# Attention scores of even and odd heads in one group per tile, and a new order of calls on four engines

## What was changed

`scores(e, t, hp)`, one group for each tile and head kind, gives way to `scores_near(e)` and `scores_far(e)`, each with the groups of both head kinds: the two mask matmuls first, then for each k the matmul of rows 0 to 63 and that of rows 64 to 127 in turn, into two banks. In the far tile each of these consists of two matmuls on 64 columns of the array, so four quarters take turns. The calls are the same otherwise. Their order changes on TensorE, VectorE, ScalarE and GpSimd.

The functions on TensorE:

```diff
-            def scores(e, t, hp):
-
-
-                q = 4 * e + part(t, hp)
-                rows = slice(64 * hp, 64 * hp + 64)
-                qe, ke = qT[e % 2], kT[e % 2]
-                after(pe, p_done, q - 1)
-                pe.wait_ge(qT_done, 2 * e + 1 + t)
-                pe.wait_ge(kT_done, 2 * e + 1 + t)
+            def mask_scores(t, hp):
+
                 pe.matmul(sc[hp][:, :], identb[:, :],
                           mask[:, t, :].unsqueeze(1).broadcast_to([128, 4, 128]),
                           start=True, stop=False, skip_group_check=True)
+
+            def scores_near(e):
+
+                qe, ke = qT[e % 2], kT[e % 2]
+                after(pe, p_done, 4 * e)
+                pe.wait_ge(qT_done, 2 * e + 1)
+                pe.wait_ge(kT_done, 2 * e + 1)
+                for hp in range(2):
+                    mask_scores(0, hp)
                 for k in range(4):
                     cols = slice(k * 128, (k + 1) * 128)
-                    if t == 0:
+                    for hp in range(2):
+                        rows = slice(64 * hp, 64 * hp + 64)
                         last = pe.matmul(sc[hp][:, cols], qe[rows, k, 0:128], ke[rows, k, 0:128],
                                          start=False, stop=True, skip_group_check=True)
-                    else:
+                        if k == 3:
+                            last.then_inc(s_done, 1)
+
+            def scores_far(e):
+
+                qe, ke = qT[e % 2], kT[e % 2]
+                pe.wait_ge(p_done, 4 * e + 2)
+                pe.wait_ge(qT_done, 2 * e + 2)
+                pe.wait_ge(kT_done, 2 * e + 2)
+                for hp in range(2):
+                    mask_scores(1, hp)
+                for k in range(4):
+                    cols = slice(k * 128, (k + 1) * 128)
+                    for hp in range(2):
+                        rows = slice(64 * hp, 64 * hp + 64)
                         for w in range(2):
                             last = pe.matmul(sc[hp][64 * w:64 * w + 64, cols],
                                              qe[rows, k, 128 + 64 * w:192 + 64 * w],
                                              ke[rows, k, 64 + 64 * w:192 + 64 * w],
                                              start=False, stop=True, skip_group_check=True)
-                last.then_inc(s_done, 1)
+                        if k == 3:
+                            last.then_inc(s_done, 1)
```

The order on TensorE:

```diff
@@ -1804,46 +1833,31 @@
             query_key(0, 1, 0)
             reduce_state(LAST, STATE - 1)
             pe.wait_ge(s_cast, 16)
-
             query_key(0, 1, 1)
+            tail_out(LAST)
             turn_query(0, 0)
+            value_rows(0, 0)
+            tail_center(LAST)
             turn_key(0, 0)
-            value_rows(0, 0)
             value_rows(0, 1)
-            tail_out(LAST)
-            scores(0, 0, 0)
+            tail_var(LAST)
             query_key(1, 0, 0)
-            tail_center(LAST)
             turn_query(0, 1)
+            scores_near(0)
             query_key(1, 0, 1)
             turn_key(0, 1)
-            tail_var(LAST)
-            scores(0, 0, 1)
             query_key(1, 1, 0)
+            turn_probs(0, 0, 0)
+            query_key(1, 1, 1)
+            scores_far(0)
+            turn_probs(0, 0, 1)
+            value_rows(1, 0)
+            turn_query(1, 0)
+            turn_key(1, 0)
+            values(0, 0, 0)
+            value_rows(1, 1)
             for b in SLOTS:
-                if has(b - 1):
-                    project(b - 1)
-                if has(b + 1):
-                    query_key(b + 1, 1, 1)
                 if has(b):
-                    scores(b, 1, 0)
-                if has(b - 1):
-                    norm_center(b - 1)
-                if has(b):
-                    turn_probs(b, 0, 0)
-                    turn_probs(b, 0, 1)
-                if has(b - 1):
-                    norm_var(b - 1)
-                if has(b + 1):
-                    value_rows(b + 1, 0)
-                if has(b):
-                    scores(b, 1, 1)
-                if has(b + 1):
-                    turn_query(b + 1, 0)
-                    turn_key(b + 1, 0)
-                    value_rows(b + 1, 1)
-                if has(b):
-                    values(b, 0, 0)
                     turn_probs(b, 1, 0)
                     values(b, 0, 1)
                 if has(b - 1):
@@ -1851,14 +1865,17 @@
                 if has(b):
                     turn_probs(b, 1, 1)
                 if has(b + 1):
-                    scores(b + 1, 0, 0)
+                    scores_near(b + 1)
                 if has(b - 1):
                     gate_rows(b - 1, 1)
+                if has(b + 1):
+                    turn_query(b + 1, 1)
                 if has(b):
-                    values(b, 1, 0)
+                    turn_heads(b, 0)
                 if has(b - 1):
                     gate_rows(b - 1, 2)
                 if has(b):
+                    values(b, 1, 0)
                     values(b, 1, 1)
                 if has(b - 1):
                     down(b - 1, 0)
@@ -1866,22 +1883,38 @@
                     down(b - 1, 2)
                 if has(b + 2):
                     query_key(b + 2, 0, 0)
-                if has(b + 1):
-                    turn_query(b + 1, 1)
                 if has(b):
-                    turn_heads(b, 0)
+                    turn_heads(b, 1)
+                if has(b + 1):
+                    turn_key(b + 1, 1)
                 if has(b + 2):
                     query_key(b + 2, 0, 1)
-                if has(b + 1):
-                    scores(b + 1, 0, 1)
                 if has(b):
-                    turn_heads(b, 1)
-                if has(b + 1):
-                    turn_key(b + 1, 1)
+                    project(b)
                 if has(b + 2):
                     query_key(b + 2, 1, 0)
                 if has_out(b - 1):
                     turn_out(b - 1)
+                if has(b + 1):
+                    scores_far(b + 1)
+                if has(b):
+                    norm_center(b)
+                if has(b + 1):
+                    turn_probs(b + 1, 0, 0)
+                if has(b + 2):
+                    query_key(b + 2, 1, 1)
+                if has(b + 1):
+                    turn_probs(b + 1, 0, 1)
+                if has(b):
+                    norm_var(b)
+                if has(b + 2):
+                    value_rows(b + 2, 0)
+                    turn_key(b + 2, 0)
+                if has(b + 1):
+                    values(b + 1, 0, 0)
+                if has(b + 2):
+                    turn_query(b + 2, 0)
+                    value_rows(b + 2, 1)
```

The loop on VectorE (the calls ahead of it move in the same way):

```diff
             for b in SLOTS:
                 if has(b):
-                    maxima(b, 0, 0)
-                if has(b + 1):
-                    rotate(b + 1, 0, 0)
-                    rotate(b + 1, 0, 1)
-                if b == 0:
-                    tail_norm(LAST)
-                if has(b + 2):
-                    shift_in(b + 2)
-                if has(b):
-                    maxima(b, 0, 1)
-                if has(b + 1):
-                    norm_sums(b + 1, 0)
-                if has(b - 1):
-                    residual(b - 1)
-                if has(b + 1):
-                    rotate(b + 1, 1, 0)
-                if has(b):
-                    maxima(b, 1, 0)
                     keep_probs(b, 0, 0)
                     keep_probs(b, 0, 1)
                 if has(b + 1):
@@ -1382,22 +1379,36 @@
                     norm_sums(b + 1, 1)
                 if has(b):
                     normalise(b, 0, 0)
+                    keep_probs(b, 1, 0)
                     normalise(b, 0, 1)
-                    keep_probs(b, 1, 0)
+                    keep_probs(b, 1, 1)
                 if has(b - 1):
                     mid_rows(b - 1, 0)
-                if has(b):
-                    keep_probs(b, 1, 1)
+                if has(b + 1):
+                    maxima(b + 1, 0, 0)
                 if has(b - 1):
                     mid_rows(b - 1, 1)
+                    mid_rows(b - 1, 2)
                 if has(b):
                     normalise(b, 1, 0)
-                if has(b - 1):
-                    mid_rows(b - 1, 2)
-                if has(b):
                     normalise(b, 1, 1)
+                if has(b + 1):
+                    maxima(b + 1, 0, 1)
                 if has(b - 1):
                     residual_out(b - 1)
+                if has(b + 3):
+                    shift_in(b + 3)
+                if has(b + 2):
+                    rotate(b + 2, 0, 0)
+                    rotate(b + 2, 0, 1)
+                if has(b):
+                    residual(b)
+                if has(b + 2):
+                    norm_sums(b + 2, 0)
+                if has(b + 1):
+                    maxima(b + 1, 1, 0)
+                if has(b + 2):
+                    rotate(b + 2, 1, 0)
```

(161 more changed lines are left out.)

## The program it belongs to

```python
# x: 32 sequences, 256 tokens, 128 channels
x = x + ga * mamba(layernorm(x) * (1 + ca) + sa)       # state scan, 16 states
h = layernorm(x) * (1 + cb) + sb
for l in range(2):                                      # two layers
    q, k, v = split(shift_token(h) @ wqkv[l])           # 8 heads of 64
    q, k = rotary_xpos(l2norm(q) * qs, l2norm(k) * ks)
    # window of 64: a block of 64 queries sees its own and the previous 64 keys
    sim = q*8 @ k^T;  sim = where(i < j or i > j + 64, -big, sim)
    h = h + (softmax(sim) @ v) @ wo[l]
    a, g = split(layernorm(shift_token(h)) @ w1[l] + b1[l])   # 341 + 341
    h = h + (a * gelu(g)) @ w2[l] + b2[l]
out = x + gb * h
```

## Baseline

| | us |
|---|---|
| median of three timed runs | 397.0 |
| profiled execution, its own time | 398.51 |
| its span on the slowest core | 396.7 (others from 392.4) |
| TensorE matmul busy | 334.7 (84%) |
| VectorE busy | 308.7 (78%) |
| ScalarE busy | 257.5 (65%) |
| GpSimd busy | 199.1 (50%) |

### Profiler output for the unedited kernel

How to read it: one execution, slowest core, us unless ns; L and a number is a source line. 1 busy time by engine, 2 the same in 40 slices (tenths; PEclk the granted TensorE clock), 3 DMA queues, 4 the chain that set the end, 5 groups by cost and what they waited for, 6 DMA issues and landing times.

```text
span 396.7 us, 5950 instructions; the slowest of 8 cores (392.4 to 396.7 us)
## 1 busy us (share of the span) xinstructions
PE 334.7 (84%) x1889; PEld 226.5 (57%) x1889; DVE 308.7 (78%) x504; ACT 257.5 (65%) x513; POOL 199.1 (50%) x237
## 2 busy tenths in 40 slices
PE   4964885988759765758889999999999999999965
PEld 3731332335314221425568887888888888887844
DVE  3657989898898999895677879789697897875722
ACT  2657393895835565223664887968778787787743
POOL 5004874598579896485162806428173472522000
PEclk9955596897979999896959999999999999999998
DMA  7760000000000000000000000000000000000000
GB/s 137 234 158 2 0 2 1 0 0 0 0 2 0 1 1 0 0 0 2 0 0 2 4 2 0 2 1 2 2 0 2 2 1 2 17 2 13 2 13 13
DMA packets 10333, 6.14 MB, mean 15 GB/s; under 512 B 4817, under 2 KB 9407, under 8 KB 10303
## 3 DMA queue, kind: packets, MB, share of 16 engines
q1 hardware_dynamic: 9863, 5.57, 5.5%
q0 software_dynamic: 144, 0.07, 0.2%
q10 hardware_dynamic: 296, 0.13, 0.1%
HBM read 5.31 MB, written 0.52 MB: 15 GB/s over the span
## 4 chain that ended last, share of the span: by engine, by line
PE 57%; DVE 24%; issue 8%; ACT 7%; POOL 2%; DMA 1%; ACTq 0%; POOLq 0%; DVEq 0%
PE bank L1566 13%; DVE hst L1091 11%; PE dbu L1605 8%; DVE dbu L1085 6%; PE bank L1643 4%; PE bank L1518 4%; PE bank L1639 4%; PE bank L1681 3%; PE bank L1704 3%; ACT dA L641 3%; PE bank L1751 2%; PE bank L1685 2%; PE bank L1633 2%; DVE hT L1173 1%; PE bank L1712 1%
## 5 line engine op out<-in xcount | busy, mean ns | idle before, releaser
L506 POOL TENSOR_TENSOR hst<-hst,cs 128x1024 f32<-128x1024 f32 x32 | 75.2, 2353 | 35.8 <-DVE hst L1091 33.1
L1091 DVE TENSOR_TENSOR_SCAN hst<-dA,dbu 128x1024 f32<-128x1024 f32 x32 | 73.2, 2286 | 3.2 <-ACT dA L641 2.1
L1518 PE MATMUL bank<-hst,ident 128*128 128x512 f32 x128 | 68.0, 662 | 3.0 <-DVE z L1111 3.0
L1566 PE MATMUL bank<-wqkv,hT 128*128 128x512 f32 x144 | 50.8, 467 | 4.2 <-DVE rot_b L1198 4.2
L870 ACT ACTIVATE pr<-bank,nb,rn 128x128 f32<-128x128 f32 x128 | 48.6, 478 | 3.9 <-DVE nb L1225 3.8
L641 ACT ACTIVATE dA<-delta,a_neg 128x510 f32<-128x510 f32 x64 | 42.3, 709 | 6.1 <-DVE hst L1091 4.7
L1518 PEld LDWEIGHTS bank<-hst,ident 128*128 128x128 f32 x128 | 27.3, 215 | 31.5 <-issue 24.7
L1085 DVE TENSOR_TENSOR dbu<-du,bank 128x1024 f32<-128x1024 f32 x32 | 39.3, 1228 | 6.7 <-PE bank L1493 3.7
L646 ACT ACTIVATE cs<-bank 128x512 f32<-128x512 f32 x32 | 18.9, 590 | 34.7 <-POOL hst L506 18.3
L557 POOL TENSOR_TENSOR rot_a<-rot_a,rot_b 128x512 f32<-128x512 f32 x32 | 40.5, 1277 | 1.7 <-DVE rot_b L1198 1.2
L1493 PE MATMUL bank<-parts,sel 96*128 96x512 bf16 x32 | 14.0, 437 | 31.5 <-DVE dbu L1085 31.5
(11 more groups left out here) (183 smaller groups left out, 725.9 us busy)
## 6 DMA issues: line engine op xcount, KB each, us to landing
wqkv_whole<-in_wqkv SPq DMA_DIRECT2D x2, 768.0 KB, 6.5
w_whole<-in_w SPq DMA_DIRECT2D x2, 341.0 KB
wo<-in_wo SPq DMA_DIRECT2D x1, 512.0 KB
out<-so SPq DMA_DIRECT2D x4, 128.0 KB, 1.8
xin<-in_x SPq DMA_DIRECT2D x2, 128.0 KB, 3.6
w_in<-in_W_in SPq DMA_DIRECT2D x1, 256.0 KB, 6.0
wmod<-in_wmod SPq DMA_DIRECT2D x1, 256.0 KB, 3.8
xin<-in_x SPq DMA_DIRECT2D x1, 256.0 KB, 6.9
```

The source lines that it names most:

```text
L506: pool.tensor_tensor(tile, tile, cs[n % 2][:, :].unsqueeze(1).broadcast_to([128, HALVES, TOK]), ALU.mult).then_inc(hc_done, 1)
L1091: dve.tensor_tensor_scan(hst[n % RING][:, :, :].rearrange("p k s -> p (k s)"), dA[n % 2][:, :, :, :].rearrange("p k b s -> p (k b s)"), db ...
L1518: last = pe.matmul(yp[k][:, :], ident[:, :], hst[n % RING][:, k, :], start=(n == 0), stop=(n == STATE - 1))
L1566: last = pe.matmul(out, left[i], right[j], start=start and n == 0, stop=stop and n + 1 == len(pairs))
```

## On the chip

New time over old: 0.944, so faster.

The changed kernel took 375.3 us (median of four runs, 373.3 to 376.5) against 397.3 us: a ratio of 0.944, 95% interval 0.938 to 0.950. That is 22.0 us less, about twice what was forecast, and outside the stated range.

A forecast was written before the change was run, and what follows sets the result against it. TensorE was taken to bound the attention stage; 1.3 us saved in each of eight items, 10.4 us, off 397.0 us gave 386.6 us, with start and drain unchanged. The range was 380 to 394 us.

The forecast's parts named there:

- TensorE sets the pace: Attention stage: one item takes 24.10 us from 256.3 us on, with TensorE busy in all of it at full clock.
- alternating row halves overlap: Near and far scores: if row halves overlap as column halves do, these cost about half.
- The gain per item: Steady attention item: at most 2.1 us, 1.6 us after weight loads, 1.3 us after waits.
- weight loads: Scores on TensorE: loads twice as dense take back part of the 2.1 us, leaving an estimated 1.6 us.
- waits: Steady item at a period near 22.5 us: some 0.3 us, with VectorE 89% and ScalarE 86% busy in a new order.
- the start stays as it is: Start of the kernel, where the clock is lower: has waits of its own, taken as unchanged.
- The drain: End of the kernel: has waits of its own, taken as unchanged.
- items were all to gain alike: All eight items: 1.3 us each, 10.4 us together.
- priced only as a risk: Slower case: no row overlap, new order and grouping add exp waits of about 0.5 us per item, 401 us; slower 0.12.

## Looking back

### Why the forecast had the right sign and half the size

The forecast was 386.6 us, 10.4 us less than before; the changed kernel took 375.3 us, 22.0 us less. The main cause is the overlap of the two row halves of the array. With both kinds of heads read from the same rows, and all else as in the changed kernel, the kernel took 388.1 us, and with the halves 375.3 us: 12 to 13 us of the 22, by 1.6 us per item (23.4 to 21.8); the scores of an item became 1.75 us shorter.

- **That TensorE sets the pace** was right. It is busy in the whole of every steady item, before (24.10 us) and after (21.80 us).
- **That alternating row halves overlap** was right, and was only inferred from column halves, which overlap in the trace of before (16 far matmuls in 1.02 us, 8 near ones in 1.08). The Trainium skill, "TensorEngine Tiling (Array Packing)", section "Key Properties", says that different tiles of the array can run weight loads and matmuls in parallel. The runs agree: 16 near matmuls took 1.98 us on one row half and 1.09 us on two.
- **The gain per item was sized too small.** Of at most 2.1 us it took 0.5 off for weight loads and 0.3 for waits, neither worked out from a row, which left 1.3. Weight loads took nothing back: the scores without masks went from 4.20 to 2.12 us, the full 2.1 us. The waits didn't come either, since TensorE is busy in all of the 21.80 us. The measured gain is 2.3 us per item in items 1 to 4.
- **Part of that full gain isn't overlap.** Putting both masks first and both kinds in one group saves 0.5 to 0.6 us per item even with no overlap: in the new order the kernel took 392.2 us with the kinds apart behind their own masks and 388.1 us with them together on the same rows, the item 24.0 and 23.4 us. Behind a mask the second near matmul starts 0.21 us after the first, the later ones every 0.11 us, and the next matmul on all rows 0.20 us after the last; joined groups have these ends once instead of twice. The Trainium skill, "TensorEngine Tiling (Array Packing)", section "Key Properties", says that a change of tiling mode drains TensorE; that matches the longer step where 128-row and 64-row matmuls meet. Such an end also stands outside the groups: in the kernel before, eight transposes right behind two of an item's four groups took 1.02 us each time where they take 0.87 elsewhere, and in the changed kernel none stand there, which goes with a gain above 2.1 us.
- **That the start stays as it is** was the step that failed outright. Item 0 is finished at 226.4 us instead of 235.1, 8.7 us earlier, where the forecast's 1.3 us per item gives 1.3. With the new order alone, and groups as slow as before, it is finished 5.7 us earlier, and that kernel took 392.2 us, 1.3% less than before (0.9 to 1.7%). In that kernel TensorE is idle for 4.8 us between 165 and 212 us instead of 9.0, and the half clock (1.2 GHz) is granted for 5.2 us instead of 17.1; in the changed kernel it is 7.2 us and 3.4 us. The trace of before had shown that there was time to gain: on the slowest core the mean granted clock between 184 and 208 us was 0.78, and a far group of item 0 took 1.90 us where 1.02 is the steady figure. How the gain splits between fewer gaps and the clock isn't separated. The two don't go together on every core: in the kernel before, TensorE had gaps of about 3 us at 170 and at 177 us on cores 0 and 7, and the half clock was granted from 178.8 to 185.6 us on core 7 and not on core 0.
- **The drain was taken as unchanged too, and items were all to gain alike.** In the seven items behind item 0 the forecast has 9.1 us, and 13.3 came (item 7 is finished at 367.5 us instead of 389.6), though the last two steps together gained 1.9 us where two steady ones gain 4.6.
- **The new order was priced only as a risk.** In a steady item it gives 0.1 us by itself, but at the two places tried in the old order the overlap gave nothing: the same groups took 414.6 and 444.4 us there, with TensorE idle for 3.2 us of 26.1 in an item of the better one. So the parts aren't a plain sum: joined, overlapping groups cost 16 us in the old order at that place (against 398.2 us of the kernel before on that chip) and save 17 in the new one (392.2 to 375.3).

By ratios to the kernel before, the parts are then about 5 us for the order, 5 us for joined groups and 12 us for the overlap; by eight times the step per item the last two are about 5 and 13 us. The intervals of the ratios are wider than that difference. By the mean span of all cores, which hangs less on the one slowest core, the overlap is 12 us again (382.6 to 370.6), and the order nearly 7 (392.5 to 385.8), which leaves some 3 for joined groups.

### What to carry to other kernels

Matmuls that use only half the rows (a contraction of 64) should alternate between the two halves, with full-height matmuls gathered ahead of the group and not between. Here each half had a bank of its own; one bank for both wasn't tried. Such a regrouping changes when every consumer gets its data, so the other engines' call order has to be laid out with it; grouping alone, at two places in the old order, made this kernel 4 and 12% slower. When a change moves calls ahead of the steady stage, price the start on its own: there TensorE was idle for 9.0 of 47 us and had the half clock for 17.1, and a new order alone brought that to 4.8 and 5.2.

### What the hardware did that was not expected

- Matmuls did not start in program order where row halves differ. In a run of the changed kernel with eight instructions of the even heads' half first and eight of the odd heads' half behind, the first odd one started at 262.732 us, 6 ns behind the fifth even one, and the last even one at 263.061 us. The Trainium skill, "TensorE: Matmul & The Clock Gate", section "The mechanism", has matmuls start and end strictly in program order; this trace differs in the starts, and the group's length bears it out (1.64 us against 1.98 with both kinds on one half), so the measurement decides. With a matmul on all rows between the halves each took 1.08 us, as in the kernel before, one behind the other.
- Row halves and column halves overlap at once. Eight near instructions on one row half took 1.08 us. Column halves alone had 16 in 1.02 us and row halves alone 16 in 1.09 us, and four quarters in turn had 32 in 1.03 us, so each split doubles the number of instructions in about the same time.
- Where the half clock was granted the overlap held as well: on core 0, from the first start of a far group of item 0 to the first instruction behind it, 16 instructions took 1.90 us before and 32 took 1.85 us after.
